# Third scores and second values ahead of the next rows' transposes in a transformer block's second phase

## What was changed

In a turn on TensorE the third transposed scores and the second values come ahead of the transposes of the next rows; the first projection comes behind the third values, the transposes of the attended rows (tiles 0 and 1) ahead of the second projection, and the transposes of the shared expert's rows behind those of the last attended tile. On ScalarE the third exponentials come ahead of the copies of the next rows and of the shared tanh, the attended copies ahead of the first projection's copies, and the copies of the shared rows behind the second projection's. No instruction is added or taken away.

```diff
 # TensorE
                 if not first:
                     shared_up(i, 2)
-                if front:
-                    rows_t(i + 2, after=None if first else i)
                 scores_t(i + 1, 2)
                 values(i + 1, 1 - par, 1)
                 if front:
-                    qkv(i + 2, 0)
-                if not first:
-                    shared_rows_t(i)
+                    rows_t(i + 2, after=None if first else i)
                 values(i + 1, 1 - par, 2)
                 if front:
+                    qkv(i + 2, 0)
+                attended_rows(i + 1, (0, 1))
+                if front:
                     qkv(i + 2, 1)
-                attended_rows(i + 1, (0, 1))
                 if not first:
                     counts(i)
                 attended_rows(i + 1, (2,))
+                if not first:
+                    shared_rows_t(i)
                 if front:
                     qkv(i + 2, 2)
                 project(i + 1, not first)
 # ScalarE
                 exponentials(i + 1, 1)
                 if not first:
                     shared_up(i, 2)
+                exponentials(i + 1, 2)
                 if front:
                     rows_t(i + 2)
                 if not first:
                     shared_tanh(i)
-                exponentials(i + 1, 2)
+                attended(i + 1)
                 if front:
                     qkv(i + 2, par, 0)
-                attended(i + 1)
+                    qkv(i + 2, par, 1)
                 if not first:
                     shared_rows_t(i)
                 if front:
-                    qkv(i + 2, par, 1)
                     qkv(i + 2, par, 2)
                 project(i + 1)
```

## What the kernel has to compute

```python
def _L0_attn_ref(x, in_proj_weight, in_proj_bias, logit_scale, head_scale, out_w, out_b):
    L, N, C = x.shape
    ...
    qkv = x @ in_proj_weight.T + in_proj_bias
    ...
    attn = jnp.einsum('nhld,nhmd->nhlm', _normalize(q), _normalize(k))
    attn = attn * ls[None]
    attn = jax.nn.softmax(attn, axis=-1)
    o = jnp.einsum('nhlm,nhmd->nhld', attn, v)
    ...
    return o @ out_w.T + out_b
...
    out = routed + shared_ffn(xt, Ws1, Bs1, Ws3, Bs3, Ws2, Bs2)
...
    h = h + _L0_attn_ref(_layernorm(h, axis=-1), ...)
    h = h + _L0_ffn_ref(_layernorm(h, axis=-1), ...)
```

## Baseline

| | |
|---|---|
| median of three runs | 3577.43 us (3574.88 to 3578.7) |
| profiled execution | 3589.71 us, span 3587.9 us |
| TensorE busy | 3059.0 us (85%) |
| VectorE busy | 2360.9 us (66%) |
| ScalarE busy | 2017.1 us (56%) |
| GpSimd busy | 826.3 us (23%) |
| share of the chain that ended last | TensorE 60%, VectorE 21%, issue 9%, ScalarE 8% |
| mean granted TensorE clock | 0.934 |

### Profiler output for the unedited kernel

The page is one execution under the profiler, slowest core; times in us unless marked ns, Lnnn a source line. Parts: engine busy times, 40 slices in busy tenths (PEclk is TensorE's granted clock), DMA queues, the critical chain, the costliest instruction groups (busy, mean ns, idle before and its releaser), DMA issues.

```text
span 3587.9 us, 84796 instructions
## 1 busy us (share of the span) xinstructions
PE 3059.0 (85%) x28231; PEld 2594.6 (72%) x28232; DVE 2360.9 (66%) x7621; ACT 2017.1 (56%) x5122; POOL 826.3 (23%) x803
## 2 busy tenths in 40 slices
PE   6798989898989899897788888888888888698994
PEld 5677777777777777775677777777776777588983
DVE  4666666666666666666577777777777777466662
ACT  2455555555555555554666666666666666366663
POOL 1100000000000000001122222222222222277885
PEclk8999999999999999998888899888899889699997
DMA  2110101011010101010011110111011011266667
GB/s 69 47 34 25 34 25 34 26 33 28 30 34 25 34 25 34 25 34 14 25 34 35 28 28 28 28 31 38 28 28 28 28 29 37 67 102 102 101 103 152
DMA packets 138868, 151.43 MB, mean 42 GB/s; under 512 B 19633, under 2 KB 122049, under 8 KB 138472
## 3 DMA queue, kind: packets, MB, share of 16 engines
q1 hardware_dynamic: 96664, 106.97, 11.0%
q0 software_dynamic: 40608, 40.93, 7.3%
q10 hardware_dynamic: 1392, 0.94, 0.1%
HBM read 85.03 MB, written 73.47 MB: 44 GB/s over the span
## 4 chain that ended last, share of the span: by engine, by line
PE 60%; DVE 21%; issue 9%; ACT 8%; SPq 1%; DVEq 1%; POOL 0%; DMA 0%; POOLq 0%; ACTq 0%
PE bank L602 7%; PE bank L1112 7%; DVE row_max L1802 6%; PE bank L822 4%; PE bank L700 3%; PE bank L983 3%; PE bank L883 3%; PE bank L706 3%; PE bank L628 3%; PE bank L849 2%; ACT work_r L1204 2%; PE bank L888 2%; DVE work_r L1930 2%; PE bank L1131 2%; PE bank L825 2%
## 5 line engine op out<-in xcount | busy, mean ns | idle before, releaser
L1222 ACT ACTIVATE work<-bank 99x396 f32<-99x396 f32 x768 | 346.9, 501 | 540.3 <-PE bank L706 539.5
L1802 DVE TENSOR_REDUCE row_max<-bank 99x2 bf16<-99x396 f32 x768 | 401.0, 563 | 112.3 <-PE bank L689 107.3
L1562 POOL TENSOR_TENSOR work_r<-work,work_r 99x384 fp32r<-99x384 f32 x128 | 109.9, 875 | 1460.6 <-ACT work_r L1204 1460.6
L1656 POOL DMA_INDIRECT acc<-work x216 | 337.8, 1564 | 110.5 <-ACT work L1505 56.6
L700 PE MATMUL bank<-work_r 128*99 128x396 f32 x768 | 317.9, 414 | 39.6 <-DVE row_max L1802 29.7
L689 PE MATMUL bank<-work_r 128*99 128x198 f32 x1536 | 262.3, 280 | 88.3 <-DVE row_max L1802 82.3
L849 PE MATMUL bank<-ident_sb,work_r 128*128 128x128 f32 x1188 | 238.2, 372 | 95.8 <-ACT work_r L1319 57.5
L849 PEld LDWEIGHTS bank<-ident_sb,work_r 128*128 128x128 f32 x1188 | 202.6, 198 | 133.4 <-ACT work_r L1319 87.8
L706 PEld LDWEIGHTS bank<-neg_ident,row_max 99*99 99x99 bf16 x3072 | 266.0, 126 | 42.5
L1358 ACT ACTIVATE work<-bank 64x256 f32<-64x256 f32 x594 | 227.3, 383 | 108.2 <-PE bank L900 97.3
L689 PEld LDWEIGHTS bank<-work_r 128*99 128x99 f32 x1536 | 178.2, 166 | 146.0 <-DVE row_max L1802 143.5
(11 more groups left out here) (244 smaller groups left out, 7430.6 us busy)
## 6 DMA issues: line engine op xcount, KB each, us to landing
work<-in_x SPq DMA_DIRECT2D x64, 588.0 KB
work<-slots SPq DMA_DIRECT2D x216, 97.0 KB, 2.1
h_dram<-work SPq DMA_DIRECT2D x64, 148.5 KB
acc<-work SPq DMA_DIRECT2D x198, 48.0 KB
out<-acc SPq DMA_DIRECT2D x4, 2376.0 KB, 20.7
work<-h_dram SPq DMA_DIRECT2D x195, 48.0 KB, 2.2
acc<-work POOLq DMA_INDIRECT x216, 3.6
slots<-work,slot_i POOLq DMA_INDIRECT x198
```

The source lines that it names most:

```text
L1222: act.activation(probs[:, pair_slot(u, p), b, :], bank[4 + b][0:B, 0:2 * SEQ], ACT.Exp)\
L1656: pool.indirect_dma_start(acc[:, :], bass.IndirectOffsetOnAxis(ap=xs[:, r, b, ROW - 1:ROW].bitcast(U32), axis=0), y_x[:, r, b, :], None, c ...
L1802: dve.tensor_reduce(row_max[:, u, b, 2 * p:2 * p + 2], bank[2 + b][0:B, 0:2 * SEQ].rearrange("p (e s) -> p e s", e=2), AX.X, ALU.max).then ...
```

## A guess before measuring

The prediction took TensorE's order, with its 1.74 us gap, to bound each second-phase turn of 41.58 us. Some 31 full turns times 0.9 us gave 28 us saved, hence 3549 us, range 3530 to 3585.

## Timing with the edit

New time over old: 1.0041, so close to no change.

The changed kernel takes 3595.81 us, the median of six runs (3584.6 to 3601.45), beside 3577.79 us for the kernel before in the same comparison: a ratio of 1.0041 (95% interval 1.0028 to 1.0054). It is slower by 0.4%.

A forecast was written before the change was run, and what follows sets the result against it.

The forecast's parts named there:

- gap of 1.74 us: TensorE, second phase: idle before the next rows' transposes; third scores put first fill it, ending at 2022.40.
- First projection near 2026.3 us: Second phase: third exponentials near 2023.0, 2.38 us, then 0.93 us row copies; projection 0.9 us earlier than 2027.24.
- Projections paced by ScalarE: Behind the first projection: ScalarE's three copies each still pace three projections, so the lead should last to the turn's end.
- 0.9 us gained in each of some 31 turns: Second-phase loop: each full turn, read as 41.58 us, gains 0.9 us by the earlier first projection, 28 us in all.
- The loss to the lower clock: TensorE, behind the 1.74 us gap: the work runs at a granted clock of 0.53, mostly the 1.2 GHz level.
- The later tanh and router on VectorE: Tanh about 2 us later delays the router, but its counts are needed only behind the second projection.
- The strongest way to a longer time: Lower clock moves onto projections: 1.7 us lost work, 0.8 us a turn net, 3602 us; slower by over 0.2%: 0.17.

## Review

### Why the prediction was wrong

The main cause: the change makes the first projection of each turn wait for ScalarE's third exponentials and then its copies of the next rows, one after the other, where the kernel before ran the exponentials beside the projection. A turn of the second phase that has the full clock from the scores on (a lone turn) goes from 39.97 to 40.64 us by it. Over 30 turns that is +20.1 us, and smaller losses to the lower clock take a part of it back (the sum is below). With half of the third exponentials left out of the changed kernel, the row copies began 1.49 us earlier, the first projection came 1.49 us earlier, the turn was 1.49 us shorter, and the kernel took 3533.13 us. With only the exponentials moved ahead on ScalarE it took 3794.82 us.

With only the scores moved ahead on TensorE and ScalarE's old order, the kernel took 3570.86 us and the lone turn 39.47 us. The first projection came at 24.28 us of the turn instead of 25.1, but its copies then waited for the exponentials, so that 0.50 us reached the end of the turn. The rest of the new order puts the first projection 1.49 us later, at 25.77 us, and makes the way from there to the end 0.32 us shorter. So the change's +0.67 us a turn is -0.50 + 1.49 - 0.32, and the 1.49 us are what half of the exponentials gave back.

Point by point:

- **The third scores and second values fill the gap of 1.74 us on TensorE ahead of the transposes of the next rows: right.** The third scores ran straight behind the up-projection, and the gap (53.8 us over all turns) was gone.
- **First projection near 2026.3 us of the span in the one turn that was read, through 2.38 us of third exponentials and then 0.93 us of row copies: right.** That turn starts at 2000.53 us, so it is 25.8 us into the turn; it came at 25.77 in the changed kernel. The line that costs the time was thus in the forecast, and its length too.
- **Projections paced by ScalarE, so that the lead or lag reaches the end of the turn: right.** From the first projection to the end it was 14.87 us in both kernels.
- **0.9 us gained in each of some 31 turns: wrong, and this step made the forecast fail.** The comparison was with a first projection at 2027.24 us, in a turn of 41.58 us whose scores behind the gap ran at a granted clock of 0.53. Every turn before was taken for such a one, and every turn after for one without loss, 0.94 us shorter. But in 11 of the 32 turns of the same trace (the shorter first turn among them) the clock did not fall there: a lone turn has 1.00 there and is done in 39.97 us. A second trace, of an execution of 3577.33 us, had 16 of 32 without it. Against a lone turn the new order loses 0.67 us. And the turns after were not free of loss either. From the forecast, 30 times -0.94 or -28 us, to the +18 us that the turns grew by it is 46 us: 19 are turns before that took less than 41.58 us, 23 are turns after that took more than 40.64 us, and 4 are the first two turns, which got longer.
- **The loss to the lower clock, which the forecast in effect took to go with the gap, fell by little.** The changed kernel has the full clock on the third scores in nearly every turn, but 5 turns of 42.9 to 46.71 us have it on the scores and the shared up-projection instead. Time above the lone turn, over the last 30 of the 32 turns: 29.5 us in the second trace of the kernel before, 23.2 us in the changed kernel.
- **The later tanh and router on VectorE, held to be harmless: right.** The counts on TensorE began behind the second projection without a wait.
- **The strongest way to a longer time, as the forecast had it, was the lower clock on the projections.** The time did get longer, but the projections kept the full clock in the turn shown. What the change cost was the exponentials' place itself. With only the exponentials moved ahead on ScalarE the lower clock did fall on the projections.

The sum, from the second trace of the kernel before to the changed kernel: 30 turns times 0.67 us are 20.1; the first turn, where no shared product delayed the transposes, loses 3.2 (34.76 to 37.93 us) and the second 0.7; the time above the lone turn falls by 6.3. That makes +17.6 us (1302.88 to 1320.49 us). The two executions differ by 20.9 us, the medians by 18.0; the other 3.3 us lie outside these turns.

Still open is how the 1.49 us divide between the row copies, which come behind the exponentials on ScalarE, and the third values, which need the same exponentials and now stand ahead of the first projection on TensorE. In the changed kernel the copies came last, 0.52 us behind the end of the third values; the two were not tried one by one.

### What to carry to other kernels

When a gap of one engine is filled by moving work ahead, look at what the other engine must do next: a chain that ran beside the critical work can end up in front of it. Ask of each waiting instruction which copies must precede it in its feeder's own order, and keep those short ones ahead of the long batch. And read more than one turn of a loop before multiplying by its count: a stretch at the lower clock in one turn may be absent in the next.

### What the runs showed of the hardware

The same 1.74 us of idle time on TensorE was followed by a granted clock of 0.53 in some turns and of 1.00 in others of one execution, with the same instructions around it. Most turns also have a stretch of lower clock early on, at the heads' transposes, where TensorE works in pieces between waits; in a long turn of the changed kernel it comes later. Stretches of the changed kernel, a long turn (heads' transposes, then scores and up-projection) and a lone one of 40.64 us (the same two):

```profile
1964.50:1972.00 7.50, 4.07 (x32) 3.44 (x32) 6.97 (x32) 7.32 (x18) 4.92 (x6) 1.00 0.18 44
1977.00:1982.00 5.00, 5.00 (x27) 4.72 (x27) 4.23 (x22) 2.52 (x7) 0.00 (x0) 0.50 0.07 17
2009.90:2017.40 7.50, 5.44 (x32) 4.65 (x32) 6.97 (x32) 7.09 (x17) 4.92 (x6) 0.77 0.17 42
2022.40:2027.40 5.00, 5.00 (x61) 4.52 (x60) 4.57 (x25) 3.26 (x10) 0.00 (x0) 1.00 0.07 19
```

In the long turn the transposes kept the full clock and the scores and up-projection behind them ran at 0.50, the 1.2 GHz level, which cost that turn 45.36 - 40.64 = 4.7 us. What decides between the two was not tried.

With only the third exponentials moved ahead on ScalarE, TensorE was busy for 1.75 of 4.80 us, and the 4.80 us of projections behind that had a granted clock of 0.50. The four projection matmuls of line 822 then took 2.93 us, where they take 1.56 at the full clock. The Trainium skill, "TensorE: Matmul & The Clock Gate", section "HAM oscillation — how this bites in real kernels", describes a loop in which a wait for a DMA ahead of each block of matmuls makes each block start at the lower clock. This run agrees, with 0.50 behind the wait, though the wait here is for ScalarE; the kernel before agrees only in part, since about half of its turns kept 1.00 behind theirs.
